# Channel weights applied to v before the spatial attention, in a fused attention and feed-forward block on eight cores

### Which function is being tuned?

```python
attn_ch = softmax(einsum('bhcn,bhdn->bhcd', q, k) * temperature)      # 16 x 16
attn_sp = softmax(einsum('bhcn,bhcm->bhnm', q, k) + bias)             # 64 x 64
out = einsum('bhcd,bhdn->bhcn', attn_ch, v)
out = einsum('bhcn,bhnm->bhcm', out, attn_sp)
out = einsum('oi,bihw->bohw', proj_w, out) + proj_b
x = x + out
# then layer norm, a two-layer network with 8-bit factors, and a second residual
```

### Which lines change?

The channel weights multiply v (transposed, so that pixels come out on the partitions) in `mix_v`, at the start of the slot in which the unit is m. That gives the turned product, so `turn_v`, `weigh_channels` and `attended` are gone, and `project` reads `u_sb` directly, in one matmul. The product lies in wide_ps, so the output layer of unit f, which writes its bank 2, waits for `vn`. The channel weights are computed one slot earlier on VectorE. The order of some steps changes on ScalarE (exponentials, `attended_pixels` ahead of `hidden_sums`), on VectorE (`add_input` and `statistics_2` earlier) and on TensorE (the hidden layer after `turn_attended` and three convolution steps).

```diff
+            def mix_v(m):
+                after(pe, "aT_ch", m)
+                gathered(pe, m)
+                after(pe, "f16", m - 3)
+                after_latest(pe, ("h16", m - 2), ("p_sp", m, PAIRS))
+                for i in range(NW // 2):
+                    for h in range(2):
+                        w = 2 * i + h
+                        for r in range(PAIRS):
+                            ch = slice(r * PC, (r + 1) * PC)
+                            last = mm(wide_ps[h * NP:(h + 1) * NP, r, i * PC:(i + 1) * PC],
+                                      v_sb[ch, m % 2, w * NP:(w + 1) * NP], aT_ch[ch, m % 2, h * NW // 2 + i, :],
+                                      start=True, stop=True)
+                last.then_inc(done["mvps"], 1)
             def weigh_v(m):
                 after(pe, "vn", m)
-                after_latest(pe, ("h16", m - 2), ("p_sp", m, PAIRS))
...
-                                      vn[px, w, r * PC:(r + 1) * PC],
+                                      vn[px, r, w, :],
             def project(m):
-                after(pe, "att_sb", m, 2)
-                for half, rows_in in enumerate((projT, proj_nextT)):
-                    last = mm(by_half(conv_ps[2][0:C, :])[:, :, half, :], rows_in,
-                              att_sb[:, half * PX // 2:(half + 1) * PX // 2].rearrange("p (i n) -> p i n", n=NP),
-                              start=True, stop=True)
-                last.then_inc(done["yps"], 1)
+                after(pe, "u1", m)
...
+                mm(conv_ps[2][0:C, :].rearrange("p (i h n) -> p i h n", h=2, n=NP), projT,
+                   u_sb[:, :].rearrange("p (h i n) -> p i h n", h=2, n=NP),
+                   start=True, stop=True).then_inc(done["yps"], 1)
             # divide_v, VectorE
-                after(dve, "vps", s)
+                after(dve, "mvps", s)
+                after(dve, "ups", s - 1)
-                    turn_ps[:, 0, 0:NQ * C].rearrange("p (h d) -> p h d", d=HD),
+                    wide_ps[:, :, 0:NW // 2 * PC].rearrange("p r (h d) -> p r h d", d=HD),
             # slot, TensorE
                     conv2(c)
+                if live(m):
+                    mix_v(m)
+                if live(c):
                     after(pe, "qsq", n)
                     conv(c, 0, 0, 4)
                 if live(f):
+                    after(pe, "vn", m)
                     output_layer(f, wide_ps[:, 2, :])
...
                 if live(m):
-                    weigh_channels(m)
+                    project(m)
                 if live(s):
                     after(pe, "f16", f)
                     spatial_scores(s)
                 if live(n):
                     turn_qk(n)
                 if live(m):
-                    project(m)
-                if live(a):
+                    turn_attended(m)
+                if live(c):
                     after(pe, "xh_lo", a)
+                    conv(c, 1, 0, 2)
                 if live(g):
                     hidden_layer(g)
                 if live(c):
-                    conv(c, 1, 0, 2)
-                if live(m):
-                    turn_attended(m)
-                if live(c):
-                    conv(c, 1, 3, 8)
-                if live(s):
-                    turn_v(s)
-                if live(c):
-                    conv(c, 1, 9, 11)
+                    conv(c, 1, 3, 11)
             # slot, ScalarE
-                if live(m):
-                    attended(m)
-                if live(s):
-                    spatial_exps(s)
-                    channel_exp(s)
+                if live(s):
+                    channel_exp(s)
+                    spatial_exps(s)
                 if live(n):
                     turned_qk(n)
+                if live(m):
+                    attended_pixels(m)
                 if live(g):
                     hidden_sums(g)
-                if live(m):
-                    attended_pixels(m)
             # slot, VectorE
-                if live(m):
-                    channel_weights(m)
-                    turn_weights(m)
...
                     lower_input(a)
+                if live(m):
+                    add_input(m)
...
                     sum_squares(c, 0, "qsq", "qss")
-                if live(m):
-                    add_input(m)
                 if live(s):
                     channel_sums(s)
                     channel_inverse(s)
+                    channel_weights(s)
+                    turn_weights(s)
                 setup_between(b, s)
+                if live(m):
+                    statistics_2(m)
                 if live(g):
                     hidden_bias(g)
-                if live(m):
-                    statistics_2(m)
```

More of the change, by code:

```diff
@@ L41, in metaformer_block_kernel @@
     KR = 3 * E + 6
-    MT = (matrices.shape[1] - 128 - NW // 2 * PC - 7 - NP - 2 * C) // (1 + 128 + C)
+    MT = (matrices.shape[1] - 128 - NW // 2 * PC - 7 - NP - C) // (1 + 128 + C)
     HID = MT * 128
@@ L71, in metaformer_block_kernel @@
         proj_bias, temp_col, b2_col, b1_col = part(C, 1), part(C, 1), part(C, 1), part(128, MT)
-        projT, proj_nextT, w1_f = part(C, C), part(C, C), part(C, HID)
+        projT, w1_f = part(C, C), part(C, HID)
         w2_f = part(128, MT * C)
@@ L136, in metaformer_block_kernel @@
         z_sp = sb("z_sp", [128, PAIRS, NW // 2, 2])
-        rz_sp = sb("rz_sp", [128, NW // 2, PAIRS, 2])
-        vn = sb("vn", [128, NW // 2, C])
+        rz_sp = sb("rz_sp", [128, PAIRS, NW // 2, 2])
+        vn = sb("vn", [128, PAIRS, NW // 2, PC])
         g_ch = sb("g_ch", [C, NW, PC])
@@ L147, in metaformer_block_kernel @@
         u_sb = sb("u_sb", [C, PX])
-        att_sb = sb("att_sb", [C, PX])
         x1 = sb("x1", [C, 2, PX])
@@ L177, in metaformer_block_kernel @@
                  "tq tk qT kT sp p_sp z_sp rz_sp gps g_ch gm_ch gs_ch "
-                 "pb e_ch z_ch rz_ch a_ch aT_ch vps vn ups u0 u1 attps att_sb yps x1 x2ps x2q hps h16 hb16 hq fps f16 "
+                 "pb e_ch z_ch rz_ch a_ch aT_ch mvps vn ups u0 u1 yps x1 x2ps x2q hps h16 hb16 hq fps f16 "
                  "fb16 out xps1 xh_hi xh_lo xT2 xs2").split()
@@ L287, in gather_v @@
                 after(sp, "kv", n)
-                after(sp, "vps", n - 2)
+                after(sp, "mvps", n - 2)
                 side = n % 2
@@ L439, in channel_exp @@
                 nc.scalar.activation(e_ch[:, :, :], gs_ch[:, :, :], ACT.Exp).then_inc(done["e_ch"], 1)
[L441 to L446, removed]
             def eight_bits(g, bank):
@@ L547, in _ @@
                     guess_norms(n)
-                if live(m):
-                    attended(m)
+                if live(s):
+                    channel_exp(s)
+                if live(g):
+                    eight_bits(g, 1)
                 if live(s):
@@ L553, in _ @@
                     turned_qk(n)
-                if live(s):
-                    channel_exp(s)
-                if live(g):
-                    eight_bits(g, 1)
                 if live(m):
@@ L830, in spatial_inverse @@
                 after(dve, "z_sp", s)
-                nc.vector.reciprocal(rz_sp[:, :, :, :], z_sp[:, :, :, :].rearrange("p r w a -> p w r a"))\
+                nc.vector.reciprocal(rz_sp[:, :, :, :], z_sp[:, :, :, :])\
                   .then_inc(done["rz_sp"], 1)
@@ L841, in divide_v @@
                 after(dve, "rz_sp", s)
-                after(dve, "vps", s)
+                after(dve, "mvps", s)
+                after(dve, "ups", s - 1)
                 nc.vector.tensor_tensor(
-                    vn[:, :, :].rearrange("p w (h d) -> p (w h) d", d=HD),
-                    turn_ps[:, 0, 0:NQ * C].rearrange("p (h d) -> p h d", d=HD),
-                    rz_sp[:, :, :, :].rearrange("p w r a -> p (w r a)").unsqueeze(2)
-                    .to_broadcast([128, NW // 2 * HEADS, HD]), ALU.mult).then_inc(done["vn"], 1)
+                    vn[:, :, :, :].rearrange("p r w (a d) -> p r (w a) d", d=HD),
+                    wide_ps[:, :, 0:NW // 2 * PC].rearrange("p r (h d) -> p r h d", d=HD),
+                    rz_sp[:, :, :, :].rearrange("p r w a -> p r (w a)").unsqueeze(3)
+                    .to_broadcast([128, PAIRS, NW, HD]), ALU.mult).then_inc(done["vn"], 1)
             def second_heads(m):
@@ L918, in _ @@
                     clamp_squares(n)
-                if live(n):
-                    channel_weights(m)
-                    turn_weights(m)
                 if live(s):
@@ L1120, in spatial_scores @@
                 scores(s)
[L1122 to L1140, removed]
             def turn_normalised(g, bank):
@@ L1166, in project @@
             def project(m):
-                after(pe, "att_sb", m, 2)
-                for half, rows_in in enumerate((projT, proj_nextT)):
-                    last = mm(by_half(conv_ps[2][0:C, :])[:, :, half, :], rows_in,
-                              att_sb[:, half * PX // 2:(half + 1) * PX // 2].rearrange("p (i n) -> p i n", n=NP),
-                              start=True, stop=True)
```

(20 more changed lines are left out.)

### What did one profiled run look like?

The page is one execution under the profiler, slowest core; times in us unless marked ns, Lnnn a source line. Parts: engine busy times, 40 slices in busy tenths (PEclk is TensorE's granted clock), DMA queues, the critical chain, the costliest instruction groups (busy, mean ns, idle before and its releaser), DMA issues.

```text
span 1204.6 us, 59471 instructions; the slowest of 8 cores (1195.2 to 1204.6 us)
## 1 busy us (share of the span) xinstructions
PE 1107.6 (92%) x22534; PEld 728.7 (60%) x22534; DVE 919.8 (76%) x3020; ACT 897.1 (74%) x1808; POOL 423.8 (35%) x521
## 2 busy tenths in 40 slices
PE   1899999999999999999999999999999999999654
PEld 0566666666666666666666666666666666666431
DVE  5378887888788877887887777888788878887551
ACT  1358878887888787878888868887888788878544
POOL 2133433333333333333434333343334333433311
PEclk9999999999999999999999989999999999999755
DMA  5132233223322332233223223222322332222100
GB/s 147 43 84 50 74 72 75 57 73 74 76 55 73 74 76 55 73 75 74 54 74 76 67 53 78 67 60 73 76 60 69 73 76 58 72 61 62 37 22 20
DMA packets 127163, 80.39 MB, mean 67 GB/s; under 512 B 87265, under 2 KB 110017, under 8 KB 126785
## 3 DMA queue, kind: packets, MB, share of 16 engines
q1 hardware_dynamic: 125746, 75.63, 26.2%
q10 hardware_dynamic: 1136, 0.96, 0.3%
HBM read 27.29 MB, written 12.58 MB: 33 GB/s over the span
## 4 chain that ended last, share of the span: by engine, by line
PE 83%; ACT 6%; issue 5%; SPq 2%; DVE 2%; DMA 2%; POOL 0%; ACTq 0%; POOLq 0%; DVEq 0%
PE conv_ps L1037 17%; PE conv_ps L1038 17%; PE wide_ps L1083 6%; PE conv_ps L1040 6%; PE conv_ps L1061 6%; PE wide_ps L1097 5%; PE turn_ps L1068 5%; PE wide_ps L1163 4%; ACT p_sp L412 4%; PE wide_ps L1192 3%; PE turn_ps L1111 3%; PE conv_ps L1138 3%; PE conv_ps L1074 2%; PE conv_ps L1068 2%; PE conv_ps L1152 2%
## 5 line engine op out<-in xcount | busy, mean ns | idle before, releaser
L1037 PE MATMUL conv_ps<-xa,conv_a 128*128 128x448 f16 (+2 forms) x1152 | 399.1, 346 | 1.9 <-DVE xb L639 1.4
L1038 PE MATMUL conv_ps<-xb,conv_b 128*128 128x448 f16 (+2 forms) x1152 | 397.9, 345 | 0.0
L980 POOL TENSOR_TENSOR p_sp<-p_sp,rel_exp 128x512 f32<-128x512 f32 x192 | 238.8, 1270 | 235.9 <-ACT p_sp L412 235.9
L969 POOL TENSOR_SCALAR xn<-xp,ln_r,ln_nb 128x96 f32<-128x96 f32 x256 | 107.6, 435 | 348.8 <-DVE ln_nb L633 348.8
L1037 PEld LDWEIGHTS conv_ps<-xa,conv_a 128*128 128x128 f16 x1152 | 112.3, 97 | 94.5 <-issue 3.2
L1038 PEld LDWEIGHTS conv_ps<-xb,conv_b 128*128 128x128 f16 x1152 | 112.9, 98 | 86.9 <-issue 1.8
L989 POOL TENSOR_TENSOR o_sb<-x,fb 96x512 f32<-96x512 f32 x64 | 73.9, 1155 | 192.2 <-DVE fb L859 192.2
L371 ACT ACTIVATE xn<-x_pix,ln_nb,ln_r 128x96 fp8e5<-128x96 f32 x256 | 98.5, 455 | 43.8 <-DVE ln_nb L633 43.8
L471 ACT ACTIVATE hq<-hb 128x1536 fp8e5<-128x1536 f16 x64 | 94.9, 1483 | 37.1 <-DVE hb L812 37.1
L818 DVE TENSOR_REDUCE z_sp<-p_sp 128x24 f32<-128x1536 f32 x64 | 112.2, 1753 | 3.7 <-POOL p_sp L980 2.5
L412 ACT ACTIVATE p_sp<-wide_ps 128x512 f32<-128x512 f32 x192 | 100.9, 598 | 10.1 <-PE wide_ps L1083 6.5
(11 more groups left out here) (116 smaller groups left out, 2338.1 us busy)
## 6 DMA issues: line engine op xcount, KB each, us to landing
xp<-x_pix SPq DMA_DIRECT2D x64, 192.0 KB, 3.6
kx<-kn SPq DMA_DIRECT2D x384, 32.0 KB, 2.0
xc<-x_chan SPq DMA_DIRECT2D x64, 192.0 KB, 3.0
out<-o_sb SPq DMA_DIRECT2D x64, 192.0 KB, 2.6
v_sb<-qv_sb SPq DMA_DIRECT2D x64, 64.0 KB, 2.6
v_sb<-v_sb SPq DMA_DIRECT2D x256, 16.0 KB, 2.2
v_sb<-kv_sb SPq DMA_DIRECT2D x64, 64.0 KB, 2.8
xr<-xa SPq DMA_DIRECT2D x128, 28.0 KB, 1.9
```

The lines of the kernel that those rows point to most:

```text
L969: nc.gpsimd.tensor_scalar(xn[0][:, j, :], xp[:, u % XB, j, :], ln_r[:, 0, j:j + 1], ln_nb[:, 0, j:j + 1], ALU.mult, ALU.add).then_inc(done ...
L980: nc.gpsimd.tensor_tensor(weights, weights, table.unsqueeze(1).to_broadcast([128, NW // 2, 2 * NP]), ALU.mult).then_inc(done["pb"], 1)
L1037: mm(dst, conv_a[:, dy + 1, cols(dx)], shifted(xa), start=(k == 0), stop=False)
L1038: mm(dst, conv_b[:, dy + 1, cols(dx)], shifted(xb), start=False, stop=False)
```

### What were the times without the change?

| | before |
|---|---|
| time, median of 3 (lowest to highest) | 1205.47 us (1203.65 to 1206.45) |
| span of the profiled execution, its slowest core | 1204.6 us |
| spans of the 8 cores | 1195.2 to 1204.6 us |
| TensorE matmul busy, share, instructions | 1107.6 us, 92%, 22534 |
| TensorE weight load busy | 728.7 us, 60% |
| VectorE busy | 919.8 us, 76% |
| ScalarE busy | 897.1 us, 74% |
| GpSimd busy | 423.8 us, 35% |
| TensorE share of the chain that ended last | 83% |
| mean granted TensorE clock of the 8 cores | 0.965 to 0.971 |

### What did the forecast say?

TensorE, busy 92%, was taken to set the pace: 0.33 + 0.79 + 0.2 (a hidden-layer wait) - 0.66 = about 0.65 us per unit, 42 us over 64; waiting for the division leaves 10 to 22 us: 1190 us, range 1168 to 1208.

### What happened to the run time?

New time over old: 1.0255, so slower.

The changed kernel takes 1235.07 us (median of 4, 1234.03 to 1236.58), the kernel before 1204.56 us beside it: ratio 1.0255, 95% interval 1.0237 to 1.0273. It is 30.5 us slower, where 1190 us were forecast. In some executions of these programs the cores of one die show a granted clock under 0.95 and the time is longer; no such execution enters a ratio or a comparison.

What follows compares the result with a forecast made beforehand.

Steps and rivals of the forecast that it cites:

- TensorE's work falls by turning v and weighing channels, and grows by the new product of v: TensorE, per unit: 0.33 us and 0.79 us removed, 48 small matmuls added at about 0.66 us, projection costing about the same.
- The division is now wanted 1.45 us earlier, against a slack of 0.5 us: Output layer on TensorE: it needs the divided v sooner than the spatial weighing did, so TensorE waits about 0.5 us per slot.
- The division ends about 0.35 us earlier, counted from projection: VectorE's chain: hidden layer about 0.5 us later, statistics of about 1.1 us leave the stretch behind it; division about 0.35 us earlier.
- The strongest way to a slower kernel: Later hidden layer delays ScalarE's conversions and VectorE's chain 0.4 us more than counted; slot 17.3 us, 1215 us; slower 0.18.
- 10 to 22 us would be left of TensorE's 42: Whole run: TensorE alone would save 42 us over 64 units; after waits for the division, 0.15 to 0.35 us per unit remains.
- a little in the drain: End of the run: a small further saving, given no size.
- The slot of 17.1 us: Kernel before: time until the same step comes back, one unit per slot, read as 618.17 - 601.07.

### Why the kernel became slower, and where the forecast was wrong

The main cause: VectorE's product for the channel weights and the transposition behind it were moved out of a gap between the division of v and the second heads, where they had cost nothing, into the full stretch of VectorE's fixed order that leads to the next division; and there the product overlaps GpSimd's product with the position bias and takes 947 ns (median), not 422. With the gaps beside them that is 0.94 + 0.44 + about 0.1 = 1.5 us in each slot. The division then sets the slot, 17.53 us in most units, with TensorE waiting 59.3 us for it in all. The runs show it from four sides. With the product left out the kernel took 1203.7 us. With all work kept, but 1.1 us of statistics moved from the full stretch into the gap, 1203.08 us. With GpSimd's product cut to a quarter, 1204.86 and 1201.86 us. And the old kernel with nothing changed but the early weights took 1244.27 us, 38 us more than before.

A smaller part of the loss has another place, the end of the run. The table has the two parts, in us: from the first to the 62nd division of v (61 slots), and from there to the end (the median of the eight cores in the profiled execution; the cores of one run differ by at most 8 us in the first part and 1.6 us in the second).

| | 61 slots | the end |
|---|---|---|
| before | 1052.2 | 76.4 |
| after | 1074.0 | 82.6 |
| after, product for the channel weights left out | 1043.3 | 82.8 |
| after, statistics moved into the gap | 1042.0 | 81.9 |
| after, GpSimd's product cut to a quarter | 1048.7 | 77.4 |
| before, with the early weights alone | 1091.0 | 76.5 |

About 22 us of the loss are in the slots, and the first two remedies give back 31 to 32 us there. About 6 us are in the end, and these two remedies leave them. Two waits are long in each of the last two slots: the division stands 4.19 us for the new product of v, which waits for ScalarE's copy of the hidden sums, and the spatial sums stand 5.15 to 5.25 us for GpSimd's product with the position bias, where it was at most 1.3 us before. With that product cut to a quarter most of the 6 us come back, though the wait of 4.19 us stays. How the two act together in the end isn't settled by a run.

Point by point:

- *TensorE's work falls by turning v and weighing channels, and grows by the new product of v.* Right. The new product started at 615.85 and the next step at 616.49, 0.64 us, against 0.66 forecast, and projection kept its cost (69.5 us in all before, 68.3 after). TensorE's busy time fell by 25.7 us, where 0.33 + 0.79 - 0.66 = 0.46 us per unit makes 29.
- *The division is now wanted 1.45 us earlier, against a slack of 0.5 us, so TensorE will wait for it.* Right in kind, and the wait stands at the output layer as forecast. It was 1.0 us per slot, not 0.5.
- *The division ends about 0.35 us earlier, counted from projection.* This is the step that failed. From the start of the steps at projection's new place it had been 606.57 + 0.56 + 17.1 - 611.98 = 12.25 us; it became 619.24 - 606.88 = 12.36 us, 0.1 later. The forecast let the first bias operation begin when the hidden sums are there: before it had begun 618.17 - 611.98 = 6.19 us after that point, and the later hidden layer adds 0.5, so 6.7 us after projection. It began 614.14 - 606.88 = 7.26 us after, 0.67 us behind the sums: VectorE's own order came too late, because the 1.5 us of channel weights were counted nowhere. Neither their place nor their new duration stood in the sum. With the product left out, and with the statistics in the gap, it began 6.71 us after projection, as forecast.
- *The strongest way to a slower kernel was the later hidden layer.* The wrong agent. The predicted end, a slot of 17.3 us and 1215 us set by the division, was of the right kind, but its trigger wasn't the hidden layer: its sums lay ready 0.67 us before VectorE came to them, and moving that one step earlier, on top of the moved statistics, gave only about 4 us.
- *10 to 22 us would be left of TensorE's 42, and a little in the drain.* With VectorE's order mended by the moved statistics the slots did give 1052.2 - 1042.0 = 10 us, the low end; TensorE still waited 27.5 us for the division there. The drain, the end of the run, went the other way: it cost about 6 us, and the time was 1203.08 us, 0.2% under before. The slot of 17.1 us that the forecast read is below the mean: the 61 slots had one of 1052.2 / 61 = 17.25 us.

The wait of the output layer for the division, placed ahead of the spatial weighing, isn't by itself the cause: with the two exchanged the kernel took 1235.7 us. There the second heads start 0.79 us earlier, but the network's bias then follows them in VectorE's order (0.35 us), and its norm of q overlaps GpSimd's last addition and takes 1077 ns, not 677.

The slowdown by overlap has a rule in the Trainium skill, "SBUF — State Buffer", section "Who interferes with whom": a VectorE instruction with two inputs in SBUF contends with a GpSimd instruction that reads SBUF, and the later of the two waits for the other. The traces agree: the product reads two SBUF tiles and took 0.42 us away from GpSimd's product and 0.59 to 1.27 us beside it. With the early weights alone it ended about 0.28 us behind the end of GpSimd's last product (534.53 against 534.25).

Of the two parts of the moved work, the slowdown by GpSimd is enough for the loss in the slots: with GpSimd's product cut to a quarter the channel weights stood at their new place with 0.42 us of product and their transposition, and the slots took 1048.7 us, 25 us less than in the changed kernel and 3.5 us less than before. (The cut also takes away whatever else ran beside that product.)

### What carries over to other kernels?

Before a step is moved on an engine with a fixed order, look at what that engine did on either side: work that fills a wait is free, and the same work a few steps on can be the whole slot, even on an engine that is busy 77% of the span. Price the moved step by what runs beside it at the new place, not by its old duration. When an engine's wait vanishes from its groups (VectorE for the hidden sums, 60.1 us before, 4.2 after), that engine has become the limit, and a cheap remedy to try is to move independent work of the same engine into the gap that opened: here it won 32 us of 1235. Look at the end of the run by itself as well: an order that is good in full slots can be worse there.

### What did the runs show of the hardware?

- A VectorE product of two SBUF tiles (96 x 256, fp32) took 421 to 423 ns where GpSimd was idle or within 0.04 us of its end, and a median of 947 and 1448 ns where GpSimd multiplied 128 x 512 tiles, depending on the order of the steps. GpSimd lost less: three of its products in a row took 3.91 us in the changed kernel and 3.73 us before, 250.1 and 238.8 us over the run.
- The norm of q (96 x 512, both inputs in SBUF) went from 677 to 1077 ns beside a GpSimd addition of 1.16 us. The bias operation (fp16, one tile in, 128 x 512) was touched too: its median is 343 to 348 ns, and at most 630 ns where it came closer to GpSimd's product.
- The division, which reads PSUM and one small SBUF tile, kept its 0.56 us beside GpSimd's normalisation (606.57 against 606.34 to 607.97 in the kernel before).
